# A state-space mixer times an FFN gate on eight cores: FFN items one step later, four banks for spread rows, another order of work

### What does this kernel compute?

```python
xn = layernorm(x)                                   # x: (4, 256, 512), eps 1e-5
zxbcdt = xn @ in_proj_w.T                           # gate 8192, x 8192, B 8*128, C 8*128, dt 128
xBC = silu(causal_conv(xBC, conv_w, taps=4) + conv_b)   # per channel
dt = softplus(dt + dt_bias);  A = -exp(A_log)       # 128 heads of 64 channels, 8 groups of B, C
Acum = cumsum over the chunk of A * dt              # chunks of 32 tokens
L = exp(segment_sum(A * dt))
Y_diag = einsum(C B^T * L, x * dt);  Y_off = C . (states carried between chunks, decayed)
y = (Y_diag + Y_off + D * x) * silu(gate)
y = y * rsqrt(mean(y * y over each of 8 groups) + 1e-5) * norm_w
s = y @ out_proj_w.T
h = silu((xn @ (gate_t * gate_s).T)) * (xn @ (up_t * up_s).T)     # FF = 1792
g = silu(h @ (down_t * down_s).T)
return x + s * g
```

### What does the change do?

Each FFN item runs one step later (`FFN_FROM` 2), so three items instead of two follow the loop. The four batches of spread rows go to four banks (`row_banks`), and waits on `under` move from `first_rows` to the first readers of the banks reused. GpSimd waits in each step for `m_done`, the product of decay and gram. The lists of all five engines have another order. The order of ScalarE's loop, all engines' work after the loop (but for TensorE's) and the first weight issues are left out here.

```diff
@@ -55,7 +55,7 @@
 CHAN_COLS = G * 10 * (TAPS + 1) + UNITS * UT
 NSPLIT = 8
 FFN_ITEMS = 16
-FFN_FROM = 1
+FFN_FROM = 2
 DIRECT = 4
 NFB = 3
 AHEAD = 2
@@ -266,6 +266,7 @@
                 return pt
             return px[0] if tokens is prev else px[1]
 
+        row_banks = (po, pyo, pg, pt)
         last_y_turned = (pt, pg, px[0], px[1])
         last_out = (po[:, 0:HID // 2], pbc[:, 0:HID // 2])
 
...
@@ -423,43 +421,43 @@
                 low(2)
                 low(4)
                 low(5)
-                ffn_load(0)
                 low(6)
                 low(9)
                 low(10)
                 low(11)
-                low(12)
+                ffn_load(0)
                 ffn_load(1)
                 ffn_load(2)
+                low(12)
                 low(13)
                 low(14)
                 for s in range(2, UNITS - 1):
                     c = s - 2
                     ahead = step_items(s + 1)
                     if s % 2 == 0:
-                        ffn_loads(s)
                         for n in ahead[0:6]:
                             low(n)
+                        ffn_loads(s)
+                        pool.wait_ge(m_done, s)
                     else:
-                        for n in ahead[0:2]:
-                            low(n)
                         y_rstd(c // 2)
-                        for n in ahead[2:5]:
+                        for n in ahead[0:4]:
                             low(n)
                         ffn_loads(s)
-                        for n in ahead[5:7]:
+                        for n in ahead[4:6]:
+                            low(n)
+                        pool.wait_ge(m_done, s)
+                        for n in ahead[6:7]:
                             low(n)
 
                 u, v, w = UNITS - 1, UNITS - 2, UNITS - 3
                 ahead = step_items(UNITS) + step_items(UNITS + 1)
                 for n in ahead[0:3]:
                     low(n)
...
@@ -536,7 +534,7 @@
                     act.wait_ge(rows_mm, k + 1)
                     for i in range(DIRECT):
                         h = k * DIRECT + i
-                        last = act.activation(lm[0][:, h, :], (po, pyo)[k % 2][:, i * OWN:(i + 1) * OWN], ACT.Relu,
+                        last = act.activation(lm[0][:, h, :], row_banks[k][:, i * OWN:(i + 1) * OWN], ACT.Relu,
                                               bias=cum[:, h:h + 1], scale=-1.0)
                     last.then_inc(under, 1)
 
@@ -613,113 +611,109 @@
                 x_high(1)
                 high(2)
                 exp_a()
+                high(3)
                 softplus()
-                high(3)
-                high(4)
                 act.wait_ge(cols_in, 16)
                 first_tap(0)
+                high(4)
                 high(5)
+                store_rows()
                 high(6)
+                first_tap(block_of(0, 0))
                 high(7)
-                first_tap(block_of(0, 0))
                 first_exponents(0)
+                first_tap(block_of(0, 1))
+                start_decays()
                 first_exponents(1)
-                store_rows()
-                start_decays()
+                high(9)
                 first_decays(0)
+                silu_conv(block_of(0, 0))
+                first_exponents(2)
                 silu_conv(0)
-                first_tap(block_of(0, 1))
-                high(9)
+                silu_conv(block_of(0, 1))
+                first_tap(block_of(1, 0))
                 high(10)
-                first_tap(block_of(1, 0))
-                silu_conv(block_of(0, 0))
+                first_exponents(3)
                 high(11)
-                silu_conv(block_of(0, 1))
-                first_exponents(2)
-                first_exponents(3)
-                ffn_silu(0)
+                first_decays(1)
                 silu_conv(block_of(1, 0))
-                first_decays(1)
-                high(12)
-                high(13)
                 first_tap(block_of(1, 1))
                 gate(0)
                 exponents(1)
+                high(12)
+                high(13)
                 high(14)
-                ffn_high(0)
                 for s in range(2, UNITS - 1):
                     a, b, c = s, s - 1, s - 2
                     ahead = step_items(s + 1)
                     if s % 2 == 0:
-                        y_high(c)
-                        first_tap(BLOCKS * (a // 2))
...
@@ -960,26 +954,25 @@
                 normalised(0)
                 normalised(1)
                 x_low(0)
+                x_full(0)
                 x_low(1)
-                x_full(0)
                 x_full(1)
                 raw_steps()
+                low(3)
                 steps()
-                low(3)
+                steps_by_token()
                 dve.wait_ge(cols_in, 16)
-                steps_by_token()
                 conv(0)
                 conv(block_of(0, 0))
+                conv(block_of(0, 1))
                 prev_steps()
                 low(7)
-                conv(block_of(0, 1))
-                grams(0)
                 conv(block_of(1, 0))
-                ffn(0)
-                decayed_gram(0)
                 x_dt_prev(0)
                 x_dt_own(0)
                 skip(0)
+                grams(0)
+                decayed_gram(0)
                 conv(block_of(1, 1))
                 for s in range(2, UNITS - 1):
                     a, b, c = s, s - 1, s - 2
@@ -989,30 +982,30 @@
                         add_prev(c)
                         gated(c)
                         decayed_gram(b)
+                        conv(BLOCKS * (a // 2))
                         y_low(c)
-                        conv(BLOCKS * (a // 2))
                         x_dt_prev(b)
                         conv(block_of(a, 0))
                         x_dt_own(b)
+                        skip(b)
                         conv(block_of(a, 1))
-                        skip(b)
                         ffn(s - FFN_FROM)
                     else:
+                        add_own(c)
                         scale_prev(c)
-                        add_own(c)
+                        grams(b // 2)
                         add_prev(c)
                         gated(c)
                         conv(block_of(a, 0))
-                        grams(b // 2)
                         y_low(c)
+                        decayed_gram(b)
+                        x_dt_prev(b)
                         y_variance(c // 2)
-                        x_dt_prev(b)
-                        decayed_gram(b)
+                        x_dt_own(b)
                         ffn(s - FFN_FROM)
-                        x_dt_own(b)
                         conv(block_of(a, 1))
+                        add_group(c // 2)
                         skip(b)
-                        add_group(c // 2)
 
                 u, v, w = UNITS - 1, UNITS - 2, UNITS - 3
                 add_own(w)
...
@@ -1097,6 +1091,7 @@
 
                     if u == 0:
                         pe.wait_ge(z_done, 1)
+                        pe.wait_ge(under, HPG // DIRECT - 1)
                     else:
                         pe.wait_ge(y_done, u)
                     for p in range(2):
@@ -1155,6 +1150,7 @@
                         if u == 0:
                             pe.wait_ge(dt_done, 1)
                             pe.wait_ge(dprev_done, 1)
+                            pe.wait_ge(under, HPG // DIRECT)
                     else:
                         pe.wait_ge(xsp_done, u + 1)
                     for t in range(UT):
@@ -1271,54 +1267,53 @@
                     pe.matmul(esuf, later[:, :], adt_prev, start=True, stop=True).then_inc(sums_mm, 1)
 
                 def first_rows(k):
-                    if k == 0:
-                        pe.wait_ge(rows_done, 1)
-                    after(pe, under, k - 1)
+                    pe.wait_ge(rows_done, 1)
+                    if k == 3:
+                        pe.wait_ge(dt_done, 1)
                     for i in range(DIRECT):
                         h = k * DIRECT + i
-                        last = pe.matmul((po, pyo)[k % 2][:, i * OWN:(i + 1) * OWN],
+                        last = pe.matmul(row_banks[k][:, i * OWN:(i + 1) * OWN],
                                          ident[:, h:h + 1].broadcast_to([P, P]), cum_rows[:, :], start=True, stop=True)
                     last.then_inc(rows_mm, 1)
 
 
                 project_steps()
                 project_bc(0)
+                project(0, 0)
                 dt_transposes()
-                project(0, 0)
+                first_rows(0)
+                project(0, 1)
                 suffix_sums()
-                first_rows(0)
                 first_rows(1)
                 first_rows(2)
-                project(0, 1)
                 project(1, 0)
                 first_rows(3)
+                gate(0)
+                project(1, 1)
                 gram(0)
-                ffn(0)
```

(98 more changed lines are left out.)

### What does the profiler show before the change?

The page is one execution under the profiler, slowest core; times in us unless marked ns, Lnnn a source line. Parts: engine busy times, 40 slices in busy tenths (PEclk is TensorE's granted clock), DMA queues, the critical chain, the costliest instruction groups (busy, mean ns, idle before and its releaser), DMA issues.

```text
span 325.0 us, 7642 instructions; the slowest of 8 cores (319.1 to 325.0 us)
## 1 busy us (share of the span) xinstructions
PE 298.0 (92%) x2236; PEld 259.5 (80%) x2236; DVE 245.6 (76%) x520; ACT 268.9 (83%) x502; POOL 243.5 (75%) x128
## 2 busy tenths in 40 slices
PE   1879598999999999999999989999999989998994
PEld 0669597988898988988798968887797969886784
DVE  3387539497987889697987887696957876679985
ACT  1399599697998899797998799897998799899361
POOL 3284645586799939995799929994899939997751
PEclk9999789999999999999999999999999999999999
DMA  7979999978999699978999797739944796400000
GB/s 140 305 210 274 285 345 310 329 294 208 269 347 351 189 303 286 331 270 223 313 333 342 230 321 274 247 116 313 361 156 177 201 351 228 158 38 0 1 2 32
DMA packets 20343, 76.88 MB, mean 237 GB/s; under 512 B 2384, under 2 KB 4048, under 8 KB 19024
## 3 DMA queue, kind: packets, MB, share of 16 engines
q1 hardware_dynamic: 18288, 65.32, 63.6%
q0 software_dynamic: 1728, 11.01, 10.3%
q10 hardware_dynamic: 288, 0.07, 0.1%
HBM read 76.06 MB, written 0.33 MB: 235 GB/s over the span
## 4 chain that ended last, share of the span: by engine, by line
PE 72%; ACT 10%; DMA 8%; issue 4%; DVE 3%; SPq 1%; POOL 1%; ACTq 0%; DVEq 0%; POOLq 0%
PE p_x L1091 25%; PE p_o L1122 11%; PE p_g L1108 8%; PE p_bc L1074 6%; PE p_y_own L1203 5%; PE p_bc L1221 5%; DMA w_raw<-in_w_items 4%; DMA ffn_w<-in_gate_t 4%; PE p_y_prev L1192 4%; PE p_t L1161 4%; ACT L496 3%; ACT w_hi L475 2%; PE p_t L1168 2%; ACT y_hi L506 2%; ACT x_conv L496 1%
## 5 line engine op out<-in xcount | busy, mean ns | idle before, releaser
L381 POOL TENSOR_TENSOR w_lo<-w_raw,w_hi 128x1024 fp32r<-128x1024 f32 (+1 forms) x95 | 230.0, 2447 | 68.8 <-ACT w_hi L475 68.4
L475 ACT ACTIVATE w_hi<-w_raw 128x1024 fp32r<-128x1024 f32 (+1 forms) x97 | 98.4, 1050 | 8.9 <-DMA w_raw<-in_w_items 8.9
L743 DVE SCALAR_TENSOR_TENSOR x_conv<-p_x,chan_cols,x_conv 128x255 f32<-128x255 f32 (+2 forms) x192 | 77.7, 474 | 6.6 <-ACT x_conv L487 6.5
L1091 PE MATMUL p_x<-xn_hi,w_hi 128*128 128x256 f32 x256 | 74.4, 290 | 0.0
L1091 PE MATMUL p_x<-xn_hi,w_lo 128*128 128x256 f32 x256 | 72.9, 285 | 0.0
L1091 PE MATMUL p_x<-xn_lo,w_hi 128*128 128x256 f32 x256 | 72.8, 284 | 0.0
L1091 PEld LDWEIGHTS p_x<-xn_hi,w_hi 128*128 128x128 f32 x256 | 49.5, 194 | 0.8
L1091 PEld LDWEIGHTS p_x<-xn_lo,w_hi 128*128 128x128 f32 x256 | 49.5, 193 | 0.3
L1091 PEld LDWEIGHTS p_x<-xn_hi,w_lo 128*128 128x128 f32 x256 | 49.4, 193 | 0.0
L487 ACT ACTIVATE x_conv<-p_x,chan_cols 128x256 f32<-128x256 f32 x64 | 32.6, 565 | 8.9 <-PE p_x L1091 8.9
L528 ACT ACTIVATE decay<-decay,dt_by_token 128x128 f32<-128x128 f32 x112 | 33.5, 390 | 0.1
(11 more groups left out here) (162 smaller groups left out, 561.4 us busy)
## 6 DMA issues: line engine op xcount, KB each, us to landing
w_raw<-in_w_items SPq DMA_DIRECT2D x104, 512.0 KB, 11.0
decay<-cum_rows_dram SPq DMA_DIRECT2D x7, 1024.0 KB, 8.9
ffn_w<-in_gate_t POOLq DMA_DIRECT2D x4, 896.0 KB, 11.7
ffn_w<-in_up_t POOLq DMA_DIRECT2D x4, 896.0 KB, 9.8
ffn_w<-in_down_t POOLq DMA_DIRECT2D x3, 1024.0 KB, 9.3
ffn_scale<-in_gate_s SPq DMA_DIRECT2D x4, 224.0 KB, 15.4
ffn_scale<-in_up_s SPq DMA_DIRECT2D x4, 224.0 KB, 6.1
x_tok<-in_x SPq DMA_DIRECT2D x2, 256.0 KB, 3.1
```

The source lines that it names most:

```text
L381: pool.tensor_tensor(lo_ring[n % NRING][:, cs], raw(n), whi[PLACE[n] % NSPLIT][:, cs].bitcast(F32), ALU.subtract).then_inc(lo_pool, 1)
L475: act.activation(whi[PLACE[n] % NSPLIT][:, cs], raw(n), ACT.Copy).then_inc(w_hi_done, 1)
L743: dve.scalar_tensor_tensor(dst[:, s:], src[:, 0:n - s], cw[:, col, TAPS - 1 - s:TAPS - s], dst[:, s:], ALU.mult, ALU.add).then_inc(taps, 1)
L1091: last = pe.matmul(bank[:, t * T:(t + 1) * T], w[:, ks], a[:, k, :], start=k == 0 and m == 0, stop=k == KH - 1 and m == 2)
```

### What were the times without the change?

| | before |
|---|---|
| time, median of 3 (lowest to highest) | 325.38 us (324.59 to 358.13) |
| profiled execution: time, span of its slowest core | 326.66 us, 325.0 us |
| spans of the eight cores | 319.1 to 325.0 us |
| busy: TensorE, ScalarE, VectorE, GpSimd | 298.0 (92%), 268.9 (83%), 245.6 (76%), 243.5 (75%) us |
| TensorE busy in 0 to 60 us / 60 to 280 us / 280 to 325 us | 43.8 / 216.1 / 38.1 us |
| DMA share in 24 to 60 us | 1.00 to 1.02 |
| one gate projection (12 matmuls) on the chain | 2.77 us |

### What happened to the run time?

The kernel now needs 1.1% less time.

| | before | after |
|---|---|---|
| time, median | 325.14 us | 321.51 us |
| ratio (95% interval) | | 0.9891 (0.9869 to 0.9914) |
| spans of the eight cores, profiled execution | 319.1 to 325.0 us, mean 321.9 | 313.2 to 318.4 us, mean 316.6 |
| busy: TensorE, ScalarE, VectorE, GpSimd (slowest core) | 298.0, 268.9, 245.6, 243.5 us | 298.9, 269.2, 238.4, 241.8 us |

The kernel became faster by 1.1%, where 2.7% was forecast. One of the six executions of each kernel took far longer (358.13 us before; 402.78 us after, with four cores at a granted clock of 0.79 to 0.80), and the ratio leaves such executions out. The profiled execution of the changed kernel took 319.99 us; the other four took 321.3 to 321.9 us, with a slowest core at 319.8 to 320.0 us.

A forecast was written before the change was run, and what follows sets the result against it. TensorE was taken to bound the kernel, busy 298.0 of 325.0 us. Gains of 3.6 + 2.6 + about 1.5 in the head and about 1 in the loop made 8.7 us, 325.4 to 316.7; expected 316.5 us, between 310 and 324.

The forecast's parts named there:

- The wait for the gate weights: First 60 us: TensorE's wait for the first FFN gate weights goes with the FFN one step later; 3.6 us.
- the head's sum: First 60 us: gains of 3.6 us from gate weights, 2.6 from the clock and about 1.5 from step sizes, added up.
- The four banks: Head: four banks let TensorE spread the rows without waiting for ScalarE; no size of its own given.
- The clock: First 60 us: the FFN item and projection slowed by the granted clock of 0.80 lose 2.6 us, to be won back.
- The step sizes: Head: a projection placed ahead covers TensorE's 2.0 us wait before turning the step sizes; about 1.5 us gained.
- The loop: Two-step loop: shorter waits give about 1 us; the reordering itself should stay near neutral.
- The tail: End of the kernel: the moved FFN item's 1.6 us falls into TensorE's idle time.
- The way to the slow side: Loop: new VectorE order and held GpSimd add some 1.5 us to each of seven two-step rounds; 327 us.

### Why the prediction missed: the head gave nothing, the loop gave five

The prediction was 316.5 us, a gain of 8.7 us, of which 7.7 in the first 60 us and 1 in the loop. The measured gain is 3.6 us (325.14 to 321.51). **What made the kernel faster is the loop:** its twelve steps from 3 to 15 fell from 217.4 to 212.2 us on average over the cores. 4.0 us of that is idle time of TensorE, which went to nothing; the rest is busy time for the same number of matmuls, and no run shows which move took it. **What kept the forecast gain away is the head,** the stretch ahead of step 3: step 3 began only 1.1 us earlier, less than the 1.6 us FFN item that was moved out of it.

Even these 1.1 us may be the difference of two executions. Averaged over 41 executions of the kernel before and 5 of the changed one, the mean span of the cores fell from 321.0 to 316.9 us. That is 4.1 us, which the loop's 5.2 less 1.0 in the tail give without the head.

- **The wait for the gate weights (forecast 3.6 us).** It went, as forecast; 3.6 us was its size on the slowest core, and the mean over the cores was 2.6. With the FFN move alone in the old lists, step 3 began 4.1 us earlier. **The step that failed is the head's sum: it counts each removed wait as time gained, without following the new lists to the next wait.** In the changed kernel TensorE waits 1.9 us for ScalarE's exponents, because the first gate needs the bank that the third batch of rows now occupies, and 2.0 us for the gram, because VectorE takes it behind three products of x.
- **The four banks** were said to let TensorE spread the rows without waiting for ScalarE. They do, but the wait moved to the first gate: 0.5 to 3.6 us by core (mean 1.7) ahead of the rows before, 1.9 to 2.6 us (mean 2.2) ahead of the gate after.
- **The clock (forecast 2.6 us back).** It lost more instead: 2.8 us on average before step 3, against 1.7 before, up to 5.1 us on the slowest core. TensorE idles 5.3 us on average between 24 and 46 us, against 4.0 before, and on six of the eight cores the granted clock falls to the lower of its two levels for 3.4 to 10.2 us between 31 and 51 us. Two cores with the same waits lost nothing, and why is open. Idle time and clock together cost 9.0 us, against 8.8 before.
- **Shown by a run:** with the first gate put behind the gram, the gram taken earlier on VectorE and the decay rows loaded early, TensorE's head lost 4.9 us instead of 9.0, step 3 began at 62.9 us, and the kernel took 317.5 us (ratio 0.9784). That is near what was forecast for the change as it stood, but by another split: step 3 began 5.1 us earlier than in the kernel before, the loop gave 4.2 us more, and the tail took back 1.3. Loading the rows early by itself took ScalarE's wait of up to 5.8 us away and left the time at 321.2 us, with 9.3 us lost in the head. From there to 4.9 us, 3.1 us is clock and 1.2 us idle time. The gate's wait went; the gram's came up again, 1.9 us long, as a wait for its product with the decays. So the gate's wait and the clock held the head; the late rows, by themselves, did not. Whether the new place of the gate and the gram is enough without the early rows was not run.
- **The old order of the head** in the changed kernel gave the same time, 321.7 us: it avoids those two waits, but then step 2 waits for the decay rows, which land at 46.5 to 50.2 us on six of the eight cores.
- **The step sizes (forecast 1.5 us).** That wait of 2.0 us on the slowest core (mean 1.4) did go: the projection placed ahead covers it. Its gain is inside the 1.6 us by which TensorE's idle time before step 2 fell, and was lost again to the clock and in step 2.
- **The loop (forecast 1 us).** The direction was right and the term was sized too small by a factor of five; that the kernel became faster at all rests on this term, which the forecast held to be nearly neutral, and so the right direction of the whole is luck. The forecast weighed only the product of decay and gram; the waits of TensorE for the turned x all went. In the kernel before, from step 3 to step 15 (us in total, times, longest):

```profile
PE p_t L1161 <- DVE x_dt_prev L764: 2.2, 3, 0.7
PE p_t L1161 <- ACT x_conv L496: 1.8, 6, 0.3
```

- **Which move gave it.** Single moves in the kernel before give parts of the loop's gain: the silu ahead of the high half of y took idle time from 4.0 to 2.9 us, the squares out of VectorE's way took it to 3.5. GpSimd's wait gives nothing in the loop: without it the steps take 212.3 us. The remaining part isn't split between the lists and the place of the FFN items, since neither could be tried alone: the FFN move in the old lists made the loop 3.0 us longer, and the new lists with the FFN moved back took 375 us.
- **The tail.** The FFN item was said to vanish in idle time. Half of it did: the tail's busy time grew by 1.9 us and its idle time shrank by 0.9, so it took 1.0 us longer.
- **The way to the slow side** that the prediction named, 1.5 us more in each round, didn't come. VectorE can be held up for far longer than that, though: its product of decay and gram has both inputs in SBUF, takes 1.22 us alone, and took 14.65 us where it fell into a row of seven GpSimd subtractions. The lists decide whether it does.

The exclusion behind this is in the Trainium skill, "SBUF — State Buffer", section "Who interferes with whom": a VectorE instruction with two SBUF inputs contends with a GpSimd instruction that reads SBUF, and the port pair that the two share is an exclusive lock. The trace agrees on the exclusion, and shows how long it can last: the product waited not for one subtraction (about 2.3 us) but for the rest of the row, and ended 1.1 us after the last of them.

### What carries over to other kernels?

Don't add up the waits that a reordering removes; walk the new list of each engine to the next semaphore, and ask which one ends last there. Price the clock apart from the idle time: in this head, moving the gate and the gram gave back 3.1 us of clock and only 1.2 us of idle time. The time fell by 1.1% with the waits moved, and by 2.2% with the gate's wait out and the rows loaded early, where the early rows alone added nothing. Where one wait is taken out and the time stays, look for the second one before the theory is dropped; and look whether a wait that was taken out has come up again under another name, as the gram's did.

### What did the hardware show unexpectedly?

- A VectorE product of 128x1024 in f32 from SBUF took 1.22 us alone and up to 17.45 us beside GpSimd's subtractions; a row of seven that lasted 16.29 us kept it until it had ended. In the kernel before, three of its sixteen took 3.4 us, off TensorE's path.
- Cores that run the same program on the same chip differ by 5 to 6 us in span, and nearly all of it comes from the first 68 us. In the changed kernel step 3 began at 63.8 us on a core that lost nothing to the clock, at 68.9 us on one that lost 5.1 us to it, and at 67.3 us on one that lost nothing to it but idled 3.1 us in step 2 after late decay rows. The time of the kernel is that of the unluckiest core.
